# One-core language-model tower: score banks, bank layout and result buffers of the attention and expert stages rearranged

### What is the reference?

```python
h = tok(x, value)                                   # (8, 500, 128)
h = h + ssm(layernorm(h))                           # long convolution
h = h + moe0(layernorm(h))                          # 8 experts, 2 picked, hidden 512
h = h + attn(layernorm(h))                          # below
h = h + moe1(layernorm(h))                          # 8 groups x 8 experts, 2 x 2 picked, hidden 256

def attn(x):                                        # 8 heads of 16, sample of 2560 keys
    q, k, v = heads(x @ Wq.T + bq), heads(x @ Wk.T + bk), heads(x @ Wv.T + bv)
    QKs = einsum('bhle,bhse->bhls', q, k[:, :, samp_idx, :]) * scale
    M = QKs.max(-1) - QKs.mean(-1)
    q_red = q at argmax(M, axis=-1)                 # one query of each head
    context = softmax(q_red k^T * scale) v          # the same for all 500 tokens
    return context @ Wo.T + bo

def moe(x):                                         # out = sum of gate * expert(x)
    y_e = relu(x @ W1_e + b1_e) @ W2_e + b2_e
```

### What was edited?

Scores are formed in groups of 3, 3 and 2 heads in two slots of three banks; the front's five pieces use the two banks left, and each is put behind a score group of its own (the 5th, 6th, 8th, 9th and 11th of twelve). For batches 3 to 7 ScalarE multiplies the gathered rows by the gates in place, and VectorE adds four tiles at once; the gathers of batches 4 to 7 wait for these adds. The parts of the first batch are subtracted on VectorE instead of GpSimd. The roots, scales and gathers of the batches move in the order of each engine. The ring of result buffers in both expert stages grows from four to eight, and so do the row buffers of the first expert stage.

```diff
 MIDROW = 2048
...
-                self.rows, self.rT = take(c.rows, 128), take(U, 128)
+                self.rows, self.rT = take(RING, 128), take(U, 128)
                 self.w1 = [tbuf[:, c.wcols * i:c.wcols * i + c.wcols] for i in range(U)]
-                self.hid, self.res = take(2, 128 * c.HC), take(U, 128)
-                self.res2 = [zbuf[:, o - 256 * n:o - 256 * n + 256].rearrange("p (o d) -> p o d", o=2) for n in (2, 1)]
+                self.hid, self.res = take(2, 128 * c.HC), take(RING, 128)
+                self.res2 = [zbuf[:, o - 256 * n:o - 256 * n + 256].rearrange("p (o d) -> p o d", o=2) for n in range(RING // 2, 0, -1)]
...
-            with sp.Fori(0, c.tiles // U) as i:
-                for u in range(1, U, 2):
-                    sp.wait_ge(S(p + "res_ready"), i * U + (u + 3))
-                    sp.dma_start(pairs[bass.ds(i * (U // 2) + u // 2, 1)].rearrange("n p o d -> p (n o) d"),
+            def tiles(first_tile, count):
+                for u in range(1, count, 2):
+                    sp.wait_ge(S(p + "res_ready"), first_tile + (u + 3))
+                    sp.dma_start(pairs[bass.ds(first_tile // 2 + u // 2, 1)].rearrange("n p o d -> p (n o) d"),
                                  ring.res2[u // 2]).then_inc(S(p + f"res_st{u - 1}"), 16)
-
-            for u in range(0, U, 2):
-                sp.wait_ge(S(p + f"res_st{u}"), 16 * (c.tiles // U + 1))
+            with sp.Fori(0, c.tiles // RING) as i:
+                tiles(i * RING, RING)
+            rest = c.tiles % RING
+            tiles(c.tiles - rest, rest)
+
+            for u in range(0, RING, 2):
+                sp.wait_ge(S(p + f"res_st{u}"), 16 * (c.tiles // RING + (u < rest) + 1))
...
-            with act.Fori(0, c.tiles // U) as i:
-                for u in range(U):
-                    act.wait_ge(S(p + "hid_filled"), i * U + (u + 4))
+
+            def tiles(first_tile, count):
+                for u in range(count):
+                    act.wait_ge(S(p + "hid_filled"), first_tile + (u + 4))
                     rectify(u + 1)
-                    act.wait_ge(S(p + "res_filled"), i * U + (u + 3))
+                    act.wait_ge(S(p + "res_filled"), first_tile + (u + 3))
                     if u % 2 == 0:
-                        act.wait_ge(S(p + f"res_st{u}"), i * 16 + 16)
+                        act.wait_ge(S(p + f"res_st{u}"), first_tile * (16 // RING) + 16)
                     s.copy(ring.res[u], ps[:, 6 + u % 2, 0:D]).then_inc(S(p + "res_ready"), 1)
+            with act.Fori(0, c.tiles // RING) as i:
+                tiles(i * RING, RING)
+            tiles(c.tiles // RING * RING, c.tiles % RING)
...
-                    sp.wait_ge(S("bank_filled"), nfill[at["score", 4 * (8 * (b - 2) + 7) + 3]])
+                    sp.wait_ge(S("scores_filled"), len(GROUPS) * (b - 1))
...
-                    if tau >= c.rows:
-                        pool.wait_ge(S(q + "turned"), tau - c.rows + 1)
-                    gp.indirect_dma_start(ring.rows[tau % c.rows], None, xrows[:, :],
+                    if tau >= RING:
+                        pool.wait_ge(S(q + "turned"), tau - RING + 1)
+                    gp.indirect_dma_start(ring.rows[tau % RING], None, xrows[:, :],
                                           bass.IndirectOffsetOnAxis(ap=holder[:, tau:tau + 1], axis=0)
-                                          ).then_inc(S(q + f"row_ld{tau % c.rows}"), 16)
+                                          ).then_inc(S(q + f"row_ld{tau % RING}"), 16)
...
-                n = 0
-                for t in range(NT):
-                    for k in range(c.K):
-                        if n >= 8:
-                            pool.wait_ge(S(q + "combined"), n - 7)
-                        gp.indirect_dma_start(got[n % 8], None, results[f][:, :],
-                                              bass.IndirectOffsetOnAxis(ap=place[f][:, k, t:t + 1], axis=0)
-                                              ).then_inc(S(q + f"got{n % 8}"), 16)
-                        n += 1
-                    if f == 0 and t >= 2 * J:
-                        at_tile = (2, 3) if t < 4 * J else (1, 2)
-                        if t % J == at_tile[0]:
-                            first_rest(t // J - 2)
-                        if t % J == at_tile[1]:
-                            second_rest(t // J - 2)
+                def gather(n):
+                    b, i = n // (J * c.K), n % (J * c.K)
+                    k, t = (i // J, J * b + i % J) if f == 0 else (i % c.K, J * b + i // c.K)
+                    if f == 0 and b > 3:
+                        pool.wait_ge(S("added"), 2 * (b - 4) + k + 1)
+                    elif n >= 8:
+                        pool.wait_ge(S(q + "combined"), n - 7)
+                    gp.indirect_dma_start(got[n % 8], None, results[f][:, :],
+                                          bass.IndirectOffsetOnAxis(ap=place[f][:, k, t:t + 1], axis=0)
+                                          ).then_inc(S(f"got{n % 8}"), 16)
+
                 if f == 0:
-                    for b in range(B - 2, B):
-                        first_rest(b)
-                        second_rest(b)
+                    for n in range(32):
+                        gather(n)
+                        if n >= 24 and n % 8 == 3:
+                            first_rest(n // 8 - 2)
+                        if n >= 24 and n % 8 == 5:
+                            second_rest(n // 8 - 2)
+                    for b in range(3, B):
+                        more = range(8 * b + 8, 8 * b + 16) if b + 1 < B else ()
+                        for n in more[0:2]:
+                            gather(n)
+                        first_rest(b - 1)
+                        for n in more[2:3]:
+                            gather(n)
+                        second_rest(b - 1)
+                        for n in more[3:]:
+                            gather(n)
+                    first_rest(B - 1)
+                    second_rest(B - 1)
+                else:
+                    for n in range(NT * c.K):
+                        gather(n)
...
+            def add(b, k):
+                dve.wait_ge(S("weighted"), 8 * (b - 3) + J * k + J)
+                if k:
+                    dve.wait_ge(S("added"), 2 * (b - 3) + k)
+                hv = h[:, J * b:J * b + J, :]
+                rows4 = zbuf[0:R, 2760 + 512 * k:2760 + 512 * k + 512].rearrange("p (j d) -> p j d", j=J)
+                TT(out=hv, in0=rows4, in1=hv, op=ALU.add).then_inc(S("added"), 1)
+                dve.wait_ge(S("added"), 2 * (b - 3) + k + 1)
             def attention(me, dve):
                 for b in range(3):
                     combine(FFN[0], b)
                     variance(h, b, b + 1)
-                    scales(13 + b, b, b + 1)
-                for g in range(8 * B):
-                    b, half, j = g // 8, g // 4 % 2, g % 4
-                    n = at["score", 4 * g]
-                    wait_bank(dve, "score", 4 * g + 3)
-                    emptied(v.tensor_reduce(out=mcol[:, j, H * b + 4 * half:H * b + 4 * half + 4],
-                                            in_=ps[0:R, n % 8:n % 8 + 4, 0:L], axis=AX.X, op=ALU.max))
-                    if b + 3 < B:
-                        if g % 8 == 1:
-                            combine(FFN[0], b + 3)
-                            variance(h, b + 3, b + 4)
-                        if g % 8 == 2:
-                            scales(16 + b, b + 3, b + 4)
+                    if b == 1:
+                        dve.wait_ge(S("part1_ready"), 1)
+                        TT(out=qk_rest, in0=qk_rest, in1=parts[:, :, 0, :], op=ALU.subtract).then_inc(S("rest_ready"), 1)
+                        dve.wait_ge(S("part2_ready"), 1)
+                        dve.wait_ge(S("rest_ready"), 1)
+                        TT(out=parts[:, :, 2, :], in0=qk_rest, in1=parts[:, :, 1, :], op=ALU.subtract).then_inc(S("parts_ready"), 1)
+                    if b < 2:
+                        scales(13 + b, b, b + 1)
+                for b in range(B):
+                    for g, (j, lo, hi) in enumerate(GROUPS):
+                        n = len(GROUPS) * b + g
+                        dve.wait_ge(S("scores_filled"), n + 1)
+                        v.tensor_reduce(out=mcol[:, j, H * b + lo:H * b + hi], in_=ps[0:R, 3 * (n % 2):3 * (n % 2) + hi - lo, 0:L],
+                                        axis=AX.X, op=ALU.max).then_inc(S("scores_read"), 1)
+                        if b + 2 < B:
+                            if g == 0 and b:
+                                for k in range(2):
+                                    add(b + 2, k)
+                                variance(h, b + 2, b + 3)
+                            if g == 2:
+                                scales(15 + b, b + 2, b + 3)
...
+                    def front_bank(b, i):
+                        act.wait_ge(S("front_filled"), 5 * b + i + 1)
+                        return ps[:, 6 + (5 * b + i) % 2, :]
+
```

(116 more changed lines are left out.)

38 lines of the change are left out of this document (8 added, 30 removed).

### Where does the old version spend its time?

One profiled execution on the slowest core, in us unless ns is written; L12 is line 12 of the kernel. 1 busy time (PEld: TensorE's weight loads), 2 busy tenths in 40 slices (PEclk: granted clock), 3 DMA queues, 4 the chain that ended last, 5 costly groups with the idle time before them and its releaser, 6 DMA issues.

```text
span 1313.8 us, 18983 instructions
## 1 busy us (share of the span) xinstructions
PE 787.0 (60%) x4781; PEld 614.0 (47%) x4782; DVE 785.7 (60%) x2221; ACT 401.1 (31%) x1087; POOL 586.1 (45%) x609
## 2 busy tenths in 40 slices
PE   0107974989996456767877601359999997731000
PEld 0104453779996223334355500138888886621000
DVE  6993367646664347877941599976666664423332
ACT  2463241524443322222001500564454442300000
POOL 7861001245554824431100000357777775377776
PEclk9658965579998555566556555559999998855555
DMA  2480078012222385667400120404444349622222
GB/s 67 141 334 1 1 241 278 2 45 67 69 72 53 81 118 90 112 105 97 75 0 0 50 73 0 132 11 96 104 104 104 105 99 72 64 61 68 61 69 60
DMA packets 116909, 111.05 MB, mean 85 GB/s; under 512 B 16779, under 2 KB 103690, under 8 KB 116618
## 3 DMA queue, kind: packets, MB, share of 16 engines
q1 hardware_dynamic: 101252, 78.56, 23.6%
q0 software_dynamic: 15616, 32.01, 13.5%
HBM read 81.03 MB, written 29.46 MB: 84 GB/s over the span
## 4 chain that ended last, share of the span: by engine, by line
PE 42%; DVE 32%; POOL 9%; issue 7%; DMA 6%; ACT 3%; SPq 0%; DVEq 0%; POOLq 0%; ACTq 0%
PE ps L510 12%; PE ps L504 11%; DVE zbuf L1029 10%; POOL zbuf L721 9%; DMA results<-zbuf 4%; DVE bnst L747 3%; DVE zbuf L964 3%; PE ps L1603 2%; PE ps L500 2%; PE ps L1521 2%; PE ps L1486 2%; PE ps L1644 2%; DMA zbuf<-results,place 2%; DVE h L1015 1%; PE ps L1693 1%
## 5 line engine op out<-in xcount | busy, mean ns | idle before, releaser
L702 POOL DMA_INDIRECT zbuf<-xrows,holder x264 | 254.9, 966 | 154.1 <-PE ps L500 105.7
L721 POOL DMA_INDIRECT zbuf<-results,place x192 | 181.9, 948 | 107.2 <-issue 48.2
L510 PE MATMUL ps<-big,zbuf 128*128 x1328 | 208.7, 290 | 31.5 <-ACT zbuf L476 25.2
L504 PE MATMUL ps<-zbuf,tbuf 128*128 128x128 f32 x1340 | 206.5, 288 | 2.1 <-DVE zbuf L435 2.1
L510 PEld LDWEIGHTS ps<-big,zbuf 128*128 128x128 f32 x1328 | 173.8, 196 | 43.2 <-issue 41.1
L504 PEld LDWEIGHTS ps<-zbuf,tbuf 128*128 128x128 f32 x1340 | 177.3, 198 | 6.7 <-DVE zbuf L435 2.2
L1029 DVE TENSOR_REDUCE zbuf<-ps 125x4 f32<-125x2000 f32 x64 | 139.2, 2234 | 45.9 <-PE ps L1494 45.2
L435 DVE COPY zbuf<-ps 128x128 f32<-128x128 f32 x264 | 76.9, 291 | 144.3 <-PE ps L504 140.0
L476 ACT ACTIVATE zbuf<-ps,tbuf 128x128 f32<-128x128 f32 x335 | 115.2, 366 | 138.4 <-PE ps L504 137.4
L1015 DVE SCALAR_TENSOR_TENSOR h<-zbuf,gate,h 125x128 f32<-125x128 f32 x192 | 68.2, 363 | 129.8 <-DMA zbuf<-results,place 125.2
L1494 PE MATMUL ps<-big 97*125 97x500 bf16 x256 | 108.6, 573 | 37.2 <-DVE zbuf L1029 22.3
(11 more groups left out here) (347 smaller groups left out, 1195.4 us busy)
## 6 DMA issues: line engine op xcount, KB each, us to landing
results<-zbuf SPq DMA_DIRECT2D x130, 128.0 KB
big<-kappa SPq DMA_DIRECT2D x8, 1750.0 KB, 20.6
big<-parts SPq DMA_DIRECT2D x96, 125.0 KB, 6.0
big<-in_L_ffn_W_dram SPq DMA_DIRECT2D x10, 1024.0 KB, 8.8
big<-in_L_ffn_W_dram SPq DMA_DIRECT2D x64, 128.0 KB, 2.7
parts<-zbuf SPq DMA_DIRECT2D x8, 750.0 KB, 4.5
zbuf<-xrows,holder POOLq DMA_INDIRECT x264, 2.7
xrows<-xbuf SPq DMA_DIRECT2D x2, 1792.0 KB
```

What stands on the lines that cost most here:

```text
L504: last = t.matmul(ps[:, (2 if k < c.HC // 2 else 4) + u % 2, 128 * k:128 * k + 128], ring.w1[u % U][:, 128 * k:128 * k + 128], ring.rT[u % ...
L510: last = t.matmul(ps[:, 6 + u % 2, 0:D], ring.hid[u % 2][:, 128 * k:128 * k + 128], w2v[:, bass.ds(e, 1), k, :].rearrange("p e d -> p (e d ...
L702: gp.indirect_dma_start(ring.rows[tau % c.rows], None, xrows[:, :], bass.IndirectOffsetOnAxis(ap=holder[:, tau:tau + 1], axis=0)).then_inc ...
L721: gp.indirect_dma_start(got[n % 8], None, results[f][:, :], bass.IndirectOffsetOnAxis(ap=place[f][:, k, t:t + 1], axis=0)).then_inc(S(q + ...
```

### How fast was the old version?

| what | before |
|---|---|
| profiled execution, its own time | 1315.64 us |
| its span | 1313.8 us |
| busy: PE, DVE, ACT, POOL | 787.0, 785.7, 401.1, 586.1 us |
| first and last score matmul start | 469.9, 666.4 us |
| one weighted add of a gathered tile (L1015, 125x128) on DVE | 363 ns mean, x192 |
| one subtraction of parts on POOL (L709, L714, 128x1000) | 2.08 us |
| one cast of parts on ACT (L1413, 128x1000) | 1025 ns |
| granted clock in 500 to 540 us, share of full speed | 0.54 |

### What was expected?

VectorE was taken to pace the score stage, with a new front-to-stack bound of about 27 us close behind. 1312 less 8 (score stage), 4 (first stack) and 1 (result buffers) gave 1299 us, range 1280 to 1317.

### Faster or slower?

About level: a run takes 0.28% more time than it did.

The kernel with the change took 1315.99 us (median of 42 runs, 1310.74 to 1319.68) against 1312.28 us for the kernel before, measured beside it (42 runs). One of the runs of before took 1782 us, with no cause on record, and is left out of the ratio. The ratio is 1.0028 with a 95% interval of 1.0020 to 1.0035: slower by 3.7 us. The profiled execution of after took 1315.15 us and its span is 1313.1 us; that of before happened to lie 3.4 us above its median, so the two spans, 1313.8 and 1313.1, do not show the 3.7 us. The stages inside them differ by far more than that.

The account below looks back on a forecast made before the run.

Parts of the forecast that it names:

- 8 us shorter: Score stage: batches 2 to 5 gain only 1 us each, batches 0, 6 and 7 more; about 8 us in all.
- the ring: Score stage, batches 2 to 5: front, two waiting gathers, subtractions, cast, store and stack loads last about 27 us; 1 us gained each.
- batches 0, 6 and 7 gain more than the others: Score stage: these batches shorten by more than the 1 us each of batches 2 to 5; no separate size given.
- the price of smaller slots: VectorE's score reductions: 32 more at an estimated 0.1 us each, 0.4 us a batch.
- 22 us by VectorE and 25 by TensorE: Score stage: a batch lasts near 22 us by VectorE alone, near 25 by TensorE, against 27.9 before.
- the 45.9 us of VectorE's waits: Score stage: nearly all once per batch, 5.53 us, while TensorE finishes the front; the change removes most of it.
- The forecast's rival: Front-to-stack chain, gathers and gate weighting inside, takes 30 us instead of 27, five times; about 1318 us; slower 0.14.
- Eight result buffers: ScalarE's 30.9 us of store waits go, but mostly where DMA engines are 0.96 busy; counted as 1 us.
- The start: First stack ready some 4 us sooner, since VectorE does batch 0's subtractions without queueing behind gathers.

### Why was the prediction wrong?

The forecast was 1299 us, faster; the kernel took 1315.99, slower by 0.28% (0.20 to 0.35). The number lies inside the forecast's range of 1280 to 1317, but the direction was wrong.

The main cause of the outcome is a ring of waits in the score stage, closed by the order of instructions on GpSimd. For batches 2 to 5 the first subtraction of the parts stands behind two gathers, these wait for VectorE's add, the add stands behind the first scores of the next batch, and these wait for the stack that the subtraction before this one began. A batch took 31 us instead of 27.9, and the score stage 212.5 us instead of 196.5. With nothing changed but the two subtractions put ahead of the gathers the kernel took 1303.0 us, 0.90% less than before (0.69 to 1.12), and the stage 196.9.

Point by point:

- The forecast added the score stage up as 8 us shorter: 4 us from four batches paced by the ring, and 4 us from the others. The stage came out 16 us longer, so 24 us were missed. The ring accounts for 16.5 of them and the other batches for 7.5.
- It named the ring, with its two gathers, and priced it at about 27 us for batches 2 to 5. **This is the first step that failed: the term was mis-sized.** The ring took 31 us. The links that the forecast priced are two subtractions (4.2), a cast (1.0), the store (4.4) and the stack loads as 5.5 us of issue and as much again to land (11), 20.6 in all; that leaves 6.4 for the add's release and the two gathers. Those took 6.8 (4.1 and 2.6), and subtractions, cast and store 10.0. The short link was the loads: from the first issue to the first score 14.1 us passed, and 15.3 in the round before. They are 3 of the 4 us by which the ring was longer. The kernel before already had the right price: there the first stack's loads were issued at 455.2 us and the first scores started at 469.9.
- It said that batches 0, 6 and 7 gain more than the others. **This is the second step that failed.** Batch 0 did gain, 6.2 us. The last three batches lost 1.8, 5.5 and 2.4 us. Of these 4.2 us are a wait of the last batch's scores for their stack, for which the forecast had nothing. The rest is largely the price of smaller slots, which it had put at 0.4 us a batch, for 32 reductions more. The reductions did cost about that (143.3 us busy against 139.2), but with groups of 3, 3 and 2 heads in two slots VectorE also waits 0.50 us for TensorE in each tile, and a batch with nothing else in it goes from 17.2 us to 19.8 (four tiles of 4.95 us). These losses stayed when the ring was gone. That is why the order alone brought the stage only to 196.9 us, not to the 188.5 of the forecast, although its batches 1 to 4 took 26.9 us each, just the 27 that the forecast had for them.
- Without the ring a batch was to last 22 us by VectorE and 25 by TensorE. The 25 does not follow from the forecast's own figures: 32 score matmuls at 1.93 us for four and 7 us for the front's pieces make 22.4. With the subtractions first and the gate weights moved behind the emptying of q and k, a batch took 25.9 us. TensorE waited for VectorE there and VectorE for TensorE, and neither was busy throughout (17.9 and 21.8 us of the 25.9). The forecast also read the 45.9 us of VectorE's waits as nearly all once per batch; six such waits of 5.2 to 6.4 us make 35 of them, and 10 lie before the first reduction.
- The forecast's rival was a ring of 30 us, at a chance of 0.14 for slower, with 1318 us. That is the mechanism that came, with 31 us four times and 1316. Its price did not follow from its own terms, though: 3 us more, five times, on 1299 gives 1314. That 1318 is close to 1316 is in part luck.
- The forecast gave the gate weighting on ScalarE no place in its sum. It did not matter in the kernel after, where ScalarE was done 10 us before the subtraction could start. With the ring gone it held q and k up, because the last gathered tile lands late behind the stack loads. Moving it took 1 us off each of four batches and 2.7 us off the stage; in the kernel's time (0.9890 against 0.9910 of before) the step lies within the intervals.
- Eight result buffers were counted at 1 us, because the stretch where ScalarE waits for stores had the DMA engines 0.96 busy. **This term was too small.** The rings alone took 0.39% off the kernel before (0.20 to 0.57), about 5 us; ScalarE's waits for stores fell from 30.9 us to 5.5. The DMA engines did not give more for it, 67 to 69 GB/s in that stretch against 70. The gain came once, where the stretch begins: over the same ten row gathers 18.1 us before and 12.9 with the rings alone. That four more buffers let the stage run four tiles further ahead before the slower pace takes hold fits this, but was not tested by a ring of another size.
- The start was counted at 4 us sooner. Putting batch 0's subtractions back on GpSimd cost 0.37% by the two ratios (1.0065 and 1.0028), about 5 us, and 4.3 us in the traces. This term held.

The sum then closes. Attention without the rings costs 0.62% (0.39 to 0.86), about 8 us, the early start included; the rings give about 5 us back. That leaves 3 us, and 3.7 us were measured, well within the intervals. The traces say the same: 16.0 - 5.8 - 7.0 = 3.2 us.

### What carries over to other kernels?

When work is moved between the queues of in-order engines, follow the loop and not only the chain: write down for one period which instruction stands ahead of which, add up the closed ring, and compare it with the period by busy time. A producer for the period after next should not stand behind an instruction that waits for the next one; here the place of two subtractions in GpSimd's order decided 16 us. Price each link by the same event in the trace, from first issue to the first consumer; the issue time and the landing time of single DMAs added together came out 3 to 4 us short for a load of twelve. When a buffer is made smaller, also look at the periods that hold nothing else: in the last batch the three-bank slots cost 2.4 us, which no average over the stage shows. Compare two traces by the same event and not by the same clock time.

### What did the runs show of the hardware that was not expected?

- VectorE and GpSimd hold each other up. Two VectorE adds (125x512 float32, both inputs in SBUF) took 1.50 or 1.51 us in all five batches of the kernel after, where no GpSimd subtraction ran beside them, and 3.38 to 3.39 us in four batches of the kernel that starts a subtraction of 2.08 us beside them. The subtraction, which had started first there, kept its 2.08 us. It is not always VectorE that loses: with both subtractions ahead of the gathers, one subtraction started at 489.15 us, 0.05 us behind an add of 0.69 us, and took 2.58 us. The Trainium skill, "SBUF — State Buffer", section "SBUF: two separate sides", says that a VectorE operation with two SBUF inputs and a GpSimd operation that reads SBUF take a shared port pair as "an exclusive lock, not a bandwidth split", whichever starts first; by that rule the second add waits until the subtraction ends, and the trace agrees (3.39 - 1.51 = 1.88 us, just under 2.08).
- Even a very small VectorE operation is held up so. In the kernel after, the product of 125x4 elements that the normalization of the next tiles waits for took 1.75 or 1.76 us each time it met GpSimd's second subtraction, and 0.16 us where it did not.

```profile
587.82 2.09 POOL L712 TENSOR_TENSOR zbuf<-zbuf 128x1000 bf16<-128x1000 f32 x1
...
588.18 1.76 DVE L776 SCALAR_TENSOR_TENSOR shift<-mv,rs 125x4 f32<-125x4 f32 x1
```

- Indirect gathers issued among the twelve loads of a stack landed 5.9, 6.0, 7.9 and 9.9 us after their issue, each later than the one before; one issued 2 us ahead of the loads took 2.7 us. Loads of a later batch can so delay rows that an engine wants now.
- Eight result buffers instead of four shortened a stage whose DMA engines were 0.96 busy in its last part, and the bytes moved per microsecond stayed as they were (69 GB/s between 1090 and 1130 us, against 70). The row gathers of that stage took 244.9 us instead of 251.9.
